# Moving the expert choice and ranking of a four-layer transformer kernel into later stages and under the expert blocks, with a re-ordered wide attention stage and fewer idle matmuls

## The chip, the cores and the metric

The kernel runs on one core of one Trainium2 chip. The metric is the device time of one execution in microseconds (us); several executions are timed and their median is given. One more execution is taken with the hardware profiler, and every row in this document comes from it. Below, PE is TensorE, DVE is VectorE, ACT is ScalarE, POOL is GpSimd and SP is the engine that issues most DMA transfers.

## The reference

Eight sequences of 256 tokens with 128 features (2,048 tokens) pass through four layers. Each layer adds a gated attention and a gated feed-forward part to x. Three of the feed-forward parts (in layers 1, 2 and 3) choose experts for every token:

```python
x = x + tanh(g_xattn[0]) * L0_xattn(layernorm(x), ctx, ctx, mask)      # 16 heads of 8
x = x + tanh(g_ffn[0])   * L0_ffn(layernorm(x))                        # three 128x128 products, tanh
x = x + tanh(g_xattn[1]) * L1_xattn(layernorm(x), ctx, mask)           # one head of 128
x = x + tanh(g_ffn[1])   * L1_ffn(layernorm(x))                        # attention, then top 2 of 8 experts
x = x + tanh(g_xattn[2]) * L2_xattn(layernorm(x), ctx, mask)           # 16 heads of 64, plus a gated feed-forward
x = x + tanh(g_ffn[2])   * L2_ffn(layernorm(x))                        # rope attention, then top 2 of 8 experts
x = x + tanh(g_xattn[3]) * L3_xattn(layernorm(x), ctx, ctx, mask)      # 16 heads of 8
x = x + tanh(g_ffn[3])   * L3_ffn(layernorm(x))                        # nearest of 8 centroids, 1 expert
...
probs = softmax(t @ w_gate)
tw, ti = top_k(probs, 2)
tw = tw / sum(tw)
for e in range(8):
    we = sum(where(ti == e, tw, 0))
    out = out + we * (gelu(t @ w1[e] + b1[e]) @ w2[e] + b2[e])
```

A token's result needs only the experts that it chose, so the kernel computes those alone.

## The kernel before

**Tiles, pairs and streams.** x stays on the chip, features on the 128 partitions. The tokens form four *pairs* of 512 (pair 0 to 3). Pairs 0 and 2 belong to stream 0, pairs 1 and 3 to stream 1; each stream has its own work tiles and four PSUM banks (SA, SB, TP, OY). For each engine a generator per stream issues a few instructions and yields; `weave` takes a step of the one stream and a step of the other in turn. The order on each engine is thus fixed by where the yields stand, and an empty slot is a bare yield (`idle`). Pairs 0 and 1 run side by side, then pairs 2 and 3.

**Stages.** There are three stages, each followed by an expert loop. Stage 1 holds layer 0 (the first `heads` block, then the small feed-forward), layer 1's attention and the attention of its feed-forward part (the second heads block). Stage 2 starts with a combine of the experts' results and holds layer 2: the wide attention (`wide`, once for each tile j=0,1 of a pair) and a heads block with rope. Stage 3 combines and holds layer 3's heads block. Each pair ends its stage with `route`: a norm, the expert logits (`route_pe`, L1106 or L1110), and on DVE in `route_dve` a copy of the logits (L1181), the largest values (L1183), the gap of the two (L1186), their indices (L1188, L1190), the one-hot picks (L1194) and the weights (L1200 to L1202), after which L1205 signals `route_done`.

**Ranking.** Tokens are then sorted by expert into blocks of 128. A *group* is two pairs: group 0 is pairs 0 and 1, group 1 is pairs 2 and 3. When the odd pair has routed, `prep_pe` and `prep_dve` rank the group: DVE sums the picks (`msum`, L1226, L1229), PE forms running counts over partitions and slots in nine matmuls (L1214, seven of L1216, L1217), and DVE turns them into each token's place (`posi`) and each block's expert (`ebi`, L1251), which signals `prepared`. In code, the count is

```python
pe.matmul(r3, before[:, :], msum[:, :, :], start=True, stop=False)
for j in range(1, GS):
    pe.matmul(r3[:, :, j:GS], ones[:, :], msum[:, :, 0:GS - j], start=False, stop=(j == GS - 1))
pe.matmul(s.SA[:, 0:NE], ones[:, :], mred[:, :], start=True, stop=True).then_inc(ranked, 1)
```

`dispatch` on POOL waits for `prepared` and scatters the group's token rows to memory by indirect DMA (L1264), 16 transfers for a group in stages 1 and 2 and 8 in stage 3. SP loads the sorted blocks back.

**What waits.** The next pair's PE work (`rest_pe`, L1360) waits for `route_done` of the pair before it on its stream; pair 3 waits for group 0's ranks as well; ACT, DVE and POOL leave two empty slots there (`catch_up`, `PREP`). The expert loop (`moe_pe`, `moe_act`, `moe_dve`, `moe_sp`) starts after both groups are ranked, and works through 46, 46 and 30 blocks: DVE copies a block's weights (L1739), PE multiplies up (L1668), DVE and ACT form the product (L1750, L1756, L1708), PE multiplies down (L1680), DVE adds or copies (L1766, L1768). In stage 1 SP's `after_first` also waits for `route_done` of all pairs before it loads the experts' second bias (L1855), which the loop needs.

**Norms.** `norm_pe` centres x (L306), takes the mean square (L317) and spreads the root (L326). For stream 1 it also issues `keep_warm` (L287), matmuls on constants whose result nobody reads: eight after the centring (`WARM_CENTRE`) and eight after the mean square.

**The wide stage.** `wide_pe` runs per tile j: the queries (L871), keys and values, then six rounds k with scores (L908), hidden products of the gated feed-forward (L936, L937), transposes (L923), the weighting (L929), and, into bank SB, the output projection of four units (`project`, L943) and four shrinking products (`shrink`, L948).

## Time and profile before

| | |
|---|---|
| three timed executions | median 1189.8 us, 1186.27 to 1193.26 |
| the profiled execution, its own time | 1191.29 us |
| its span, first to last instruction | 1189.2 us |
| mean granted TensorE clock | 0.896 of full speed |
| PE busy | 1023.4 us, 86% of the span |
| PE's weight loads | 857.8 us, 72% |
| DVE busy | 688.9 us, 58% |
| ACT busy | 441.7 us, 37% |
| POOL busy | 375.9 us, 32% |

Busy times overlap: engines work side by side, and a weight load lies under the matmul before it. The page gives the granted clock and the busy shares in tenths; 9 is nine tenths or more, and a granted clock of 0.50 is 1.2 GHz of 2.4 GHz. Matmuls are pipelined and their ends are modelled, so a row's duration can reach past the start of the next row.

### The profile page before, as it was taken

Reading aid. Unit: us, or ns where it says so; the run is one execution under the profiler, and the core shown is the slowest. Engines: PE = TensorE matmul, PEld = TensorE weight load, DVE = VectorE, ACT = ScalarE, POOL = GpSimd, SP = SyncE. Lnnn points to the kernel's source line nnn. Section 1 sums busy time; section 2 is a strip of 40 time slices with the busy share of each in tenths; the row PEclk is TensorE's granted clock in tenths of the full one; section 3 lists DMA queues with packets and bytes.
Section 4 is the critical chain, followed back from the end, with each engine's and each line's share of the span. In section 5 each row is a group of like instructions: output and inputs, shape, how many; then the busy total and the mean of one; then the engine's idle time right before and its main releaser. Section 6 shows DMA issues by size and latency. Waiting matters only on the chain.

```text
span 1189.2 us, 25265 instructions
## 1 busy us (share of the span) xinstructions
PE 1023.4 (86%) x9782; PEld 857.8 (72%) x9782; DVE 688.9 (58%) x1574; ACT 441.7 (37%) x969; POOL 375.9 (32%) x328
## 2 busy tenths in 40 slices
PE   7988889889699896979878898988799989899794
PEld 5756767667599875867566776747799867768783
DVE  5646646556666649392754848366565556364462
ACT  4634526345243324241432333334233254153230
POOL 3022243220513345122324411232504274343222
PEclk9988969989799989988887998989799999597697
DMA  9100001000523240000000100000123130010132
GB/s 350 58 1 1 2 12 45 1 1 2 165 82 90 54 180 15 5 1 1 2 1 18 36 1 1 1 1 2 58 61 96 51 123 17 3 36 1 45 87 74
DMA packets 54035, 52.95 MB, mean 45 GB/s; under 512 B 6816, under 2 KB 49312, under 8 KB 53024
## 3 DMA queue, kind: packets, MB, share of 16 engines
q1 hardware_dynamic: 48800, 40.85, 10.6%
q0 software_dynamic: 5120, 10.50, 3.0%
q8 instruction: 81, 1.33, 0.5%
q14 instruction: 34, 0.28, 0.1%
HBM read 34.02 MB, written 17.30 MB: 43 GB/s over the span
## 4 chain that ended last, share of the span: by engine, by line
PE 70%; DVE 18%; POOL 5%; issue 4%; DMA 1%; ACT 1%; SPq 0%; DVEq 0%; POOLq 0%
PE bank L1668 12%; PE bank L1680 7%; PE bank L506 6%; PE bank L493 4%; PE bank L306 4%; PE bank L287 4%; POOL small L363 3%; PE bank L480 3%; PE bank L326 3%; PE bank L871 3%; PE bank L317 2%; DVE probs L1055 2%; PE bank L943 2%; DVE mx L688 2%; PE bank L471 2%
## 5 line engine op out<-in xcount | busy, mean ns | idle before, releaser
L363 POOL TENSOR_TENSOR small<-small,neghalf 128x4 f32<-128x4 f32 x56 | 56.2, 1019 | 381.0 <-DVE small L386 250.5
L1668 PE MATMUL bank<-xTs,qx 128*128 128x128 f32 x1160 | 161.2, 287 | 10.0 <-DVE qx L1739 6.3
L1668 PEld LDWEIGHTS bank<-xTs,qx 128*128 128x128 f32 x1160 | 144.4, 198 | 22.1 <-issue 17.0
L1290 POOL DMA_INDIRECT yg<-ybuf,posi x80 | 78.8, 985 | 181.8 <-DMA ybuf<-otx 155.5
L688 DVE TENSOR_REDUCE mx<-bank 128x8 f32<-128x512 f32 x128 | 88.1, 689 | 51.6 <-PE bank L480 49.4
L1680 PE MATMUL bank<-wmoe,otx 128*128 x764 | 106.6, 277 | 4.4 <-DVE otx L1768 3.0
L1264 POOL DMA_INDIRECT xbuf<-rows,posi x80 | 80.5, 1007 | 66.8 <-DVE ebi L1251 39.0
L592 ACT ACTIVATE probs<-probs 128x512 f32<-128x512 f32 x128 | 74.6, 624 | 68.7 <-DVE probs L691 68.7
L1680 PEld LDWEIGHTS bank<-wmoe,otx 128*128 128x128 f32 x764 | 95.1, 192 | 5.9 <-issue 5.5
L588 ACT ACTIVATE probsT<-bank 128x512 f32<-128x512 f32 x128 | 73.1, 596 | 61.2 <-PE bank L493 58.8
L1739 DVE COPY qx<-wmoe 128x512 f32 (+1 forms) x122 | 63.9, 524 | 38.0 <-issue 29.0
L506 PEld LDWEIGHTS bank<-vblk,probsT 128*64 128x64 f32 x2048 | 67.5, 137 | 25.0 <-issue 17.9
L691 DVE TENSOR_TENSOR probs<-bank,mx 128x512 f32<-128x512 f32 x128 | 82.5, 686 | 2.2
L493 PE MATMUL bank<-csb,probs 128*128 128x128 f32 x512 | 75.8, 280 | 5.1 <-ACT probs L592 5.1
L1149 POOL TENSOR_TENSOR probs<-probs,mx 128x512 f32<-128x512 f32 x32 | 38.0, 1209 | 128.6 <-DVE mx L1070 128.6
L506 PE MATMUL bank<-vblk,probsT 128*64 128x18 f32 x2048 | 77.0, 213 | 0.0
L287 PE MATMUL bank<-warm_x,warm_w 128*128 128x224 bf16 x480 | 70.3, 266 | 0.0
L1756 DVE TENSOR_TENSOR otx<-otx,bank 128x384 f32<-128x384 f32 (+1 forms) x76 | 38.1, 501 | 48.7 <-ACT otx L1708 39.6
L1708 ACT ACTIVATE otx<-bank 128x384 f32<-128x384 f32 (+1 forms) x76 | 34.1, 448 | 82.2 <-PE bank L1668 82.2
L344 ACT ACTIVATE probs<-bank 128x256 f32<-128x256 f32 x80 | 30.7, 383 | 90.1 <-PE bank L306 87.9
L326 PE MATMUL bank<-csb,small 128*128 128x128 f32 x224 | 46.3, 361 | 20.2 <-POOL small L363 20.2
L493 PEld LDWEIGHTS bank<-csb,probs 128*128 128x128 f32 x512 | 55.3, 140 | 9.0 <-ACT probs L592 7.0
(267 smaller groups left out, 1987.2 us busy)
## 6 DMA issues: line engine op xcount, KB each, us to landing
ybuf<-otx SPq DMA_DIRECT2D x122, 64.0 KB
xblk<-xbuf SPq DMA_DIRECT2D x26, 256.0 KB
wmoe<-in_w_moe SPq DMA_DIRECT2D x3, 2048.0 KB, 9.5
wmoe<-in_w_moe SPq DMA_DIRECT2D x1, 3072.0 KB, 10.1
xbuf<-otx SPq DMA_DIRECT2D x2, 1472.0 KB, 20.5
wmoe<-in_w_moe SPq DMA_DIRECT2D x1, 1536.0 KB, 14.6
xbuf<-rows,posi POOLq DMA_INDIRECT x80, 2.3
yg<-ybuf,posi POOLq DMA_INDIRECT x80
```

Of the source, the lines that this page charges most:

```text
L287: nc.tensor.matmul(s.OY[:, 16 * VCOLS:], warm_w[:, :], warm_x[:, :], start=True, stop=True, skip_group_check=True)
L326: mm = pe.transpose(bank[:, i * P:(i + 1) * P], s.col(1)[:, at + i:at + i + 1].to_broadcast([P, P]), C("ident"))
L363: g.tensor_tensor(s.col(1)[:, at:at + PC], s.col(0)[:, at:at + PC], neghalf[:, 0:PC], ALU.pow)\
L493: mm = pe.transpose(TP[:, b * P:(b + 1) * P], s.probs[:, k % 2, b * P:(b + 1) * P], C("ident"))
L506: mm = pe.matmul(OY[b2 * SEQ:(b2 + 1) * SEQ, at:at + VCOLS], s.probsT[:, k % 2, q:q + SEQ], s.vblk[:, BT * tile + 2 * i + b2, 2 * g + hp, ...
L592: a.activation(s.probs[:, k % 2, :], s.probs[:, k % 2, :], ACT.Exp).then_inc(*c.give("exped"))
L688: link(c, dve.tensor_reduce(s.mx[:, k % 2, :], by_head((s.SA, s.SB)[k % 2][:, :]), AX.X, ALU.max))
L691: dve.tensor_tensor(by_head(s.probs[:, k % 2, :]), by_head((s.SA, s.SB)[k % 2][:, :]), s.mx[:, k % 2, :].unsqueeze(2).to_broadcast([P, 8, ...
L1264: nc.gpsimd.indirect_dma_start(xbuf[g].ap(), bass.IndirectOffsetOnAxis(ap=posi[g][:, k * GS + i:k * GS + i + 1], axis=0), rows[g][:, i, :] ...
L1290: nc.gpsimd.indirect_dma_start(yg[:, p % 2, k, i, :], None, ybuf[g].ap(), bass.IndirectOffsetOnAxis(ap=posi[g][:, j:j + 1], axis=0)).then_ ...
L1668: mm = pe.matmul(U[half][:, ch * P:(ch + 1) * P], w[:, 0:P], xTs[:, na % 3, :], start=True, stop=True)
L1680: mm = pe.matmul(YB[:, 0:P], aT[:, na % 3, ch * P:(ch + 1) * P], wmoe[:, bass.ds(e * (H * P) + at, P)], start=(ch == 0), stop=(ch == H - 1))
```

## The change

It has four parts.

1. `WARM_CENTRE` goes from 8 to 0: 336 idle matmuls instead of 480.
2. **Group 0's choice and ranking.** `route_dve` of pairs 0 and 1 only copies the logits, which signals `logits`; PE, SP and the expert loop wait for that in place of `route_done`. The rest (`best`, `chosen`, `prep_dve`) becomes a generator, `behind_first`, whose steps are taken by the DVE of pairs 2 and 3: inside the first heads block in stages 1 and 3, inside the wide stage in stage 2. `prep_pe` for group 0 is issued inside the same block of pair 3, in bank TP (SB in stage 2), and POOL starts `dispatch` of group 0 in pair 3's last heads block instead of after pair 1.
3. **Group 1's** `chosen` and `prep_dve` are stepped through `behind_second` inside the expert loop, one step an iteration, with `prep_pe` at iteration 4, 4 and 2 in the free columns of bank YB; its scatter follows. `prep_pe` has three matmuls instead of nine, and `prep_dve` has three more prefix sums (`msum2`, `msum4`, `upto_slot`) and one copy of the counts (`ranks`).
4. **The wide stage.** Chunk 0 of the hidden products moves ahead of the rounds and the others one slot forward; the shrinking products and projections are gathered in bank SA in rounds 2 to 5, instead of in SB in rounds 4 and 5. In `heads`, the mask product of bank SA is issued a step before its scores (`forbid`).

```diff
-WARM_CENTRE, WARM_MEAN, WARM_PROJ, WARM_HEADS = 8, 8, 3, (1, 2, 3)
+WARM_CENTRE, WARM_MEAN, WARM_PROJ, WARM_HEADS = 0, 8, 3, (1, 2, 3)
...
@@ heads_pe
+                if j == 1 and ranked_for is not None:
+                    prep_pe(TP, 0, *ranked_for)
+                    pe.wait_ge(ranks_taken, NG * ranked_for[0] + ranked_for[1] + 1)
                 if j >= 1:
                     transposes(2 * j - 1)
...
+                if j < ROUNDS - 1:
+                    pe.wait_ge(*c.next("shifted"))
+                    forbid(SA, (j + 1) // 2)
...
@@ heads_dve
             for j in range(ROUNDS + 1):
-                if behind is not None:
-                    next(behind, None)
-                yield from idle(2)
+                for _ in range(2):
+                    if behind is not None:
+                        next(behind, None)
+                    yield
                 if j < ROUNDS:
                     maximum(2 * j)
+                if j == 1 and behind is not None:
+                    next(behind, None)
                 yield
...
@@ wide_pe
             for k in range(6):
                 if k == 0:
                     scores(0)
                 elif k == 1:
-                    hidden(1)
+                    hidden(2)
                 else:
                     weigh(k - 2)
                 yield
-                if k == 1:
+                if k == 0:
+                    hidden(1)
+                elif k == 1:
                     scores(1)
-                elif k < 4:
-                    hidden(k)
+                elif k == 2:
+                    hidden(3)
+                    pe.wait_ge(*c.next("big_added"))
+                    shrink(0)
+                    shrink(1)
+                elif k == 3:
+                    shrink(2)
+                    project(0)
                 elif k == 4:
-                    pe.wait_ge(*c.next("big_added"))
-                    pe.wait_ge(*c.next("big_added"))
-                    project(0)
-                    for ch in range(3):
-                        shrink(ch)
+                    pe.wait_ge(*c.next("big_hidden_done"))
+                    shrink(3)
+                    project(1)
                 else:
                     project(2)
-                    pe.wait_ge(*c.next("big_hidden_done"))
-                    shrink(3)
                 yield
                 if 1 <= k < 5:
                     transposes(k - 1)
                 elif k == 5:
+                    pe.wait_ge(*c.next("big_added"))
+                    if ranked_for is not None:
+                        prep_pe(SB, 0, *ranked_for)
                     pe.wait_ge(*c.next("contextT_taken"))
                     project(3).then_inc(*c.give("projected"))
...
@@ route_dve
             dve.wait_ge(*c.next("projected"))
-            link(c, dve.tensor_copy(s.lg[:, :, :].rearrange("p s e -> p (s e)"), s.OY[:, 0:PC * NE]))
+            dve.tensor_copy(s.lg[:, :, :].rearrange("p s e -> p (s e)"), s.OY[:, 0:PC * NE])\
+               .then_inc(*c.give("logits"))
+            if p >= 2:
+                best(s, c, l)
...
+        def behind_first(s, c, l, p):
+
+            best(s, c, l)
+            yield
+            yield from chosen(s, c, l, p)
+            if p == 1:
+                yield from prep_dve(s, c, l, 0)
...
-        def prep_pe(s, c, l, g):
+        def prep_pe(bank, at, l, g):
             pe = nc.tensor
             pe.wait_ge(counted, NG * l + g + 1)
-            pe.wait_ge(s.sems["route_done"], NG * l + g + 1)
-            r3 = s.SB[:, 0:NE * GS].rearrange("p (e s) -> p e s", e=NE)
-            pe.matmul(r3, before[:, :], msum[:, :, :], start=True, stop=False)
-            for j in range(1, GS):
-                pe.matmul(r3[:, :, j:GS], ones[:, :], msum[:, :, 0:GS - j], start=False, stop=(j == GS - 1))
-            pe.matmul(s.SA[:, 0:NE], ones[:, :], mred[:, :], start=True, stop=True).then_inc(ranked, 1)
...
+            r3 = bank[:, at:at + NE * GS].rearrange("p (e s) -> p e s", e=NE)
+            pe.matmul(r3, notbefore[:, :], msum[:, :, 1:], start=True, stop=False, skip_group_check=True)
+            pe.matmul(r3, ones[:, :], upto_slot[:, :, :], start=False, stop=True, skip_group_check=True)
+            pe.matmul(bank[:, at + NE * GS:at + NE * GS + NE], ones[:, :], upto_slot[:, :, GS - 1], start=True,
+                      stop=True, skip_group_check=True).then_inc(ranked, 1)
...
         def rest_pe(s, c, l, p):
             if p >= 2:
                 nc.tensor.wait_ge(*c.next("token_rows_taken"))
-                nc.tensor.wait_ge(*c.next("route_done"))
-            if p == NPAIR - 1:
-                nc.tensor.wait_ge(ranks_taken, NG * l + 1)
+                nc.tensor.wait_ge(*c.next("logits"))
...
         def lane_pool(s, c, l, extra):
-                if p % 2 == 1:
-                    yield from idle(PREP)
-                    if p < NPAIR - 1:
-                        extra.append(dispatch(l, p // 2))
+                begin = (lambda: extra.append(dispatch(l, 0))) if p == NPAIR - 1 else None
+                yield from (a1_pool, a2_pool, a3_pool)[l](s, c, p, begin)
...
+        RANK_AT = (4, 4, 2)
         def moe_pe(l, cs):
-                pe.wait_ge(*c.next("route_done"))
-            pe.wait_ge(ranks_taken, NG * l + NG)
+                pe.wait_ge(*c.next("logits"))
...
+                if it == RANK_AT[l]:
+                    prep_pe(YB, 2 * P, l, 1)
...
         def moe_dve(l, cs):
+            rest = behind_second(l, cs)
...
+                if it == RANK_AT[l]:
+                    next(rest)
                 if 0 <= it - 1:
                     down(it - 1)
+                if it >= -1:
+                    next(rest, None)
...
                 def after_first():
                     for p in range(NPAIR):
-                        sp.wait_ge(streams[p % 2].sems["route_done"], p // 2 + 1)
+                        sp.wait_ge(streams[p % 2].sems["logits"], p // 2 + 1)
```

How the change moves instructions stands below at three places; a row gives the line, the operation, what is written from what, and the count. Lines are those of the kernel the rows belong to. First, PE between pairs 0, 1 and pairs 2, 3 of stage 1, before:

```order
L1106 MATMUL bank<-vsb,xn 128x8 x4
L306 MATMUL bank<-xs,csb 128x256 x2
L1214 MATMUL bank<-msum,before 128x64
L1216 MATMUL bank<-msum,ones 128x8x7
L1216 MATMUL bank<-msum,ones 128x8x6
L1216 MATMUL bank<-msum,ones 128x8x5
L1216 MATMUL bank<-msum,ones 128x8x4
L1216 MATMUL bank<-msum,ones 128x8x3
L1216 MATMUL bank<-msum,ones 128x8x2
L1216 MATMUL bank<-msum,ones 128x8
L1217 MATMUL bank<-mred,ones 128x8
L317 MATMUL bank<-csb,probs 128x1 x4
```

And the same place in the changed kernel, where L1148 are the logits, L309 the centring, L320 the mean square and L290 the idle matmuls:

```order
L1148 MATMUL bank<-vsb,xn 128x8 x4
L1140 MATMUL bank<-csb,xn 128x128 x4
L1148 MATMUL bank<-vsb,xn 128x8 x4
L309 MATMUL bank<-xs,csb 128x256 x4
L320 MATMUL bank<-csb,probs 128x1 x8
L290 MATMUL bank<-warm_x,warm_w 128x224 x8
L329 MATMUL bank<-csb,small 128x128 x8
L444 MATMUL bank<-ctxs,w_early 128x256
L445 MATMUL bank<-un,w_early 128x512
L444 MATMUL bank<-ctxs,w_early 128x256
```

The nine counting matmuls are gone from this place, and the two streams' norms stand in one row each.

Second, PE at the end of the wide stage of a pair of tiles, before (L943 projects, L948 shrinks, L923 transposes, L929 weighs):

```order
L943 MATMUL bank<-otx,w_mid 128x256 x2
L948 MATMUL bank<-qx,w_early 128x256 x3
L943 MATMUL bank<-otx,w_mid 128x256 x2
L948 MATMUL bank<-qx,w_early 128x256 x3
L923 MATMUL bank<-csb,probs 128x128 x8
L943 MATMUL bank<-otx,w_mid 128x256 x4
L929 MATMUL bank<-probsT,vdiag 128x128 x8
L943 MATMUL bank<-otx,w_mid 128x256 x2
L948 MATMUL bank<-qx,w_early 128x256
L943 MATMUL bank<-otx,w_mid 128x256 x2
L948 MATMUL bank<-qx,w_early 128x256
L943 MATMUL bank<-otx,w_mid 128x256 x4
```

In the changed kernel (L967 projects, L972 shrinks, L954 transposes, L960 weighs):

```order
L967 MATMUL bank<-otx,w_mid 128x256 x2
L972 MATMUL bank<-qx,w_early 128x256
L967 MATMUL bank<-otx,w_mid 128x256 x2
L954 MATMUL bank<-csb,probs 128x128 x8
L960 MATMUL bank<-probsT,vdiag 128x128 x8
L972 MATMUL bank<-qx,w_early 128x256
L967 MATMUL bank<-otx,w_mid 128x256 x2
L972 MATMUL bank<-qx,w_early 128x256
L967 MATMUL bank<-otx,w_mid 128x256 x2
L954 MATMUL bank<-csb,probs 128x128 x8
L960 MATMUL bank<-probsT,vdiag 128x128 x8
L967 MATMUL bank<-otx,w_mid 128x256 x8
```

All shrinking products and half of the projections now stand ahead of the last weighting (the last L960), the first five matmuls of each stream ahead of the last but one as well.

Third, DVE at the end of stage 1 and the start of the expert loop, before (L1238 to L1251 are the last part of the ranking, L1736 and L1739 fetch the first block's expert and weights):

```order
L1238 TENSOR_TENSOR base<-endb,nbf 128x8
L1239 SCALAR_TENSOR_TENSOR rk<-base,bank 128x64
L1244 TENSOR_TENSOR prod<-pick,rk 128x64 x2
L1246 TENSOR_REDUCE posf<-prod 128x16
L1247 CAST posi<-posf 128x16
L1248 TENSOR_TENSOR cmpb<-endb,iota 128x184
L1250 TENSOR_REDUCE ebf<-cmpb 128x23
L1251 TENSOR_SCALAR ebi<-ebf 128x23
L1736 TENSOR_LOAD ebi
L1736 ISA x2
L1739 ISA
L1739 COPY qx<-wmoe 128x512
```

In the changed kernel (L1241 is the gap, L1805 and L1808 fetch a block's expert and weights, L1819 is the product, L1248 finds the indices):

```order
L1241 TENSOR_TENSOR gap<-top 128x4
L1805 TENSOR_LOAD ebi
L1805 ISA x2
L1808 ISA
L1808 COPY qx<-wmoe 128x512
L1805 TENSOR_LOAD ebi
L1805 ISA x2
L1808 ISA
L1808 COPY qx<-wmoe 128x512
L1819 ISA
L1819 TENSOR_TENSOR otx<-bank,vsb 128x512
L1248 MAX_INDEX topi<-top,lg 128x8 x4
```

The expert loop's first weights now follow the gap directly, and the indices come after the first products.

## Rows read from the trace of the kernel before

**Rows 1.** The page: the chain's shares by engine.

```profile
PE 70%; DVE 18%; POOL 5%; issue 4%; DMA 1%; ACT 1%; SPq 0%; DVEq 0%; POOLq 0%
```

**Rows 2.** Windows: stretch, length; busy PE, PEld, DVE, ACT, POOL (instructions); granted clock, DMA share, GB/s.

```profile
147.06:169.23 22.17, 15.52 (x67) 13.80 (x67) 9.39 (x57) 3.05 (x10) 7.19 (x7) 0.55 0.01 4
219.89:226.47 6.58, 6.29 (x49) 5.46 (x49) 1.76 (x4) 2.78 (x9) 2.53 (x3) 1.00 0.00 0
301.13:316.21 15.08, 4.92 (x20) 4.31 (x21) 8.56 (x54) 2.25 (x5) 2.97 (x4) 0.56 0.49 112
615.25:646.65 31.40, 20.61 (x92) 17.13 (x92) 13.24 (x57) 5.48 (x17) 9.23 (x9) 0.64 0.01 5
...
416.83:432.71 15.88, 13.43 (x73) 12.04 (x74) 4.45 (x11) 5.28 (x16) 7.12 (x8) 0.79 0.78 311
...
829.96:844.06 14.10, 4.92 (x20) 4.30 (x21) 8.43 (x46) 1.90 (x4) 3.15 (x3) 0.57 0.00 0
1022.09:1042.79 20.70, 16.01 (x75) 13.67 (x75) 8.70 (x42) 2.64 (x8) 6.16 (x6) 0.56 0.02 6
...
949.77:960.00 10.23, 8.23 (x57) 6.98 (x57) 3.43 (x9) 2.64 (x8) 4.92 (x5) 0.91 0.84 327
...
1104.02:1115.04 11.02, 4.94 (x22) 4.32 (x21) 5.42 (x34) 1.17 (x3) 0.90 (x1) 0.50 0.00 0
```

**Rows 3.** PE's timeline, middle of stage 1: start, duration, what, idle before.

```profile
152.25 2.05 PE L306 MATMUL bank<-xs,csb 128*128 128x256 f32 x4 [5.19 <-issue]
...
154.41 3.10 PE L1216 MATMUL bank<-msum,ones 128*128 128x56 f32 x14
```

**Rows 4.** Windows: a first heads block of pairs 2, 3; the loops after stages 1, 2.

```profile
169.23:211.00 41.77, 39.48 (x588) 28.35 (x588) 28.56 (x47) 23.23 (x44) 19.31 (x18) 0.95 0.12 38
...
316.21:417.00 100.79, 95.98 (x781) 90.48 (x782) 65.80 (x137) 36.23 (x90) 36.48 (x35) 0.98 0.32 99
844.06:947.00 102.94, 101.48 (x861) 99.01 (x861) 60.71 (x135) 34.69 (x91) 39.24 (x36) 0.98 0.26 74
```

**Rows 5.** Windows as in rows 2: four wide rounds of pairs 0, 1, then the tail.

```profile
442.20:476.60 34.40, 25.19 (x227) 21.80 (x227) 31.58 (x56) 14.78 (x28) 17.39 (x16) 0.96 0.05 15
476.60:491.20 14.60, 14.60 (x84) 13.24 (x83) 1.62 (x4) 3.33 (x6) 5.14 (x4) 0.99 0.02 6
```

**Rows 6.** DVE's timeline, ends of stages 1 and 2.

```profile
300.37 1.11 DVE L1186 TENSOR_TENSOR gap<-top 128x4 f32<-128x4 f32 x1
...
829.35 0.17 DVE L1186 TENSOR_TENSOR gap<-top 128x4 f32<-128x4 f32 x1
...
843.40 0.56 DVE L1739 COPY qx<-wmoe 128x768 f32 x1 [0.65 <-DVE ebi L1251]
```

**Rows 7.** The chain that ended last, end of stage 1: start, duration, what.

```profile
306.32 0.03 SPq L1852
...
309.62 4.93 DMA probs<-in_vecs
```

**Rows 8.** PE's timeline in that tail.

```profile
478.34 1.46 PE L948 MATMUL bank<-qx,w_early 128*128 128x256 f32 x6
```

**Rows 9.** Timeline of PE and ACT, a norm with idle matmuls.

```profile
211.47 1.68 ACT L344 ACTIVATE probs<-bank 128x256 f32<-128x256 f32 x4 [1.22 <-PE bank L306]
212.56 0.93 PE L287 MATMUL bank<-warm_x,warm_w 128*128 128x224 bf16 x8
213.33 1.86 PE L317 MATMUL bank<-csb,probs 128*128 128x1 f32 x16
```

**Rows 10.** DVE's timeline in the first of these loops.

```profile
342.28 0.43 DVE L1739 COPY qx<-wmoe 128x512 f32 x1 [0.47 <-issue]
```

**Rows 11.** The page: scatter transfers on POOL; busy, mean ns; idle before.

```profile
L1264 POOL DMA_INDIRECT xbuf<-rows,posi x80 | 80.5, 1007 | 66.8 <-DVE ebi L1251 39.0
```

**Rows 12.** Windows as in rows 2: layer 1 attention, a waiting PE and what follows.

```profile
232.00:236.00 4.00, 1.49 (x24) 1.01 (x19) 3.72 (x12) 1.85 (x5) 0.00 (x0) 1.00 0.01 4
238.00:244.00 6.00, 6.00 (x23) 3.59 (x21) 1.50 (x2) 1.31 (x4) 0.00 (x0) 0.50 0.00 0
```

254 lines of the change are left out of this document (146 added, 108 removed).

## Prediction

> **What bounds the kernel now.** I read the page first. The chain that ended last runs 70% over PE and 18% over DVE [rows 1], so time is won where PE has nothing to do, or where what it does can lie elsewhere. The windows show where. At the middle and the end of each stage PE is idle and its clock is near 0.5: these are the six places where experts are chosen and tokens ranked. In the middle of stage 1 PE is busy 15.52 of 22.17 us at 0.55; at the end of stage 1 4.92 of 15.08, at the end of stage 2 4.92 of 14.10, at the end of stage 3 4.94 of 11.02 at 0.50 [rows 2]. The timeline shows the order there: the centring (L306) of the next pair starts after 5.19 us of idleness, and the seven L1216 take 3.10 us ahead of the norm's other matmuls [rows 3]. The expert loops and the wide stage's tail are the opposite: PE is busy 95.98 of 100.79 us [rows 4] and 14.60 of 14.60 [rows 5].
>
> **The six places.** The change leaves only a copy of the logits between PE's logits and its next work. For each place I take a stretch that already looks as it will.
> - Middle of stage 1: from the last logits to the first product of the next block 22.17 us. The same norm between two blocks of that stage takes 6.58 us at a clock of 1.00 [rows 2]. Gain 15.6.
> - Middle of stage 2: 31.40 us up to the first query, with combine, norm, ranking. Where nothing is ranked, at the start of the stage, the stretch from the combine to the first query takes 15.88 us [rows 2]. Gain 15.5.
> - Middle of stage 3: 20.70 us up to the heads block, against 10.23 from the combine on at the stage's start [rows 2]. Gain 10.5.
> - End of stage 2: the last expert number is ready at 842.75, the weight copy's 843.40 less the 0.65 of idleness before it, and the first up product starts at 844.06: 1.3 us [rows 2, 6]. With the logits at 829.96, copied and compared by about 831.2, the first up product comes at 832.5. Gain 11.5.
> - End of stage 3: likewise from 1104.02 to 1106 instead of 1115.04 [rows 2]. Gain 9.0.
> - End of stage 1 is limited by something else. SP's loads of the second bias start at 306.32, when `route_done` is given, and the last of the eight is issued at 309.62 and takes 4.93 us [rows 7]; PE then starts 1.7 us later at 316.21. With `logits` in its place they start when the second stream's logits are copied. DVE reaches that copy only after the gap at 300.37, 1.11 us long [rows 6], so at 301.7: 4.6 us earlier. Gain 4.6 and no more, as the bias transfers remain.
>
> Sum 66.7. One bound is the idle time alone, without what the half clock costs: 6.65 + 10.79 + 4.69 in the three middles plus 10.16 + 9.18 + 6.08 at the ends [rows 2], 47.6 together with all of it removed; the other is 66.7 with the loop's start after stage 1 freed as well, 73.
>
> **The wide tail.** After the four rounds that DVE paces (31.58 of 34.40 us busy) PE alone is busy for 14.60 us [rows 5]. By the order, three of the four shrinking products and one projection (two matmuls) of each stream leave it for earlier rounds: 10 matmuls. Three of them take 1.46 us [rows 8], 0.49 each; 84 records in 14.60 us, two to a matmul, give 0.35 [rows 5]. At 0.43 the tail loses 4.3 us for each tile. They go into rounds in which PE has 9 us idle in 34 [rows 5], so they cost nothing while DVE paces. Against that stands the first hidden product ahead of the rounds: four matmuls at 0.43, 1.7 us, that nothing hides at first, and DVE's work on it. It saves DVE a like step in round 3, so I charge 1 of the 4.3. Two tiles for each of the two times two pairs are four tails of 3.3 us, 13 in all; 0 to 17 by the bounds. If DVE's rounds lengthen instead, the cover is gone and it is near 0.
>
> **Fewer idle matmuls.** 144 go, eight in each of 18 norms of stream 1. Eight occupy PE from 212.56 to 213.33, 0.77 us [rows 9]: 13.9 in all if each were on the path. ACT's squares end at 213.15 [rows 9], so the stream-0 half of the mean square could start at once and the other half 0.2 us before it does now. I take 8; the lower end is 0 where the squares come later, and below 0 by the clock rival.
>
> **The clock at the loop's entries.** PE's 4.92 us of work at 0.56 [rows 2] would take 2.8 at 1.00. Three entries give 0 to 6; I take 4.
>
> **Costs.** (a) The three counting matmuls now stand in pair 3's blocks, with a wait for DVE's sums and one for the copied counts. Fourteen records of L1216 take 3.10 us [rows 3], so six take 1.3; with half a microsecond of waiting 1.8 each time, 5.4. The ends are 1.3 and, if DVE is a whole step late, some 4 each. (b) DVE's nine steps in the heads block share it with softmax work; in the block behind the middle of stage 1 DVE is busy 28.56 of 41.77 us that PE fills with 39.48 [rows 4], so most is covered: 1.8, from 0 to 6. (c) Group 1's choice and ranking move under the expert loop. At the three ends DVE is busy 8.56, 8.43 and 5.42 us [rows 2], nearly all of it such work; with the added sums and copy about 8.3, 8.3 and 7.1 move. The loops have DVE busy 65.80 of 100.79 and 60.71 of 102.94, but what lies between is partly DVE's own sequencer, 0.47 us ahead of a weight copy [rows 10], and each step stands ahead of the next block's weights that PE waits for. I let 5, 2 and 4 leak, 11; the ends are 0 and all of it, 24. (d) Group 1's scatter starts only after its ranking, seven blocks or some 16 us into the loop at 2.2 us a block (100.79 over 46 [rows 4]). Its 16 transfers of 1.01 us [rows 11], taken as 1.3 with what lies between them, end some 37 us after the loop began, and group 1's first block is due after 23 blocks, 50 us: safe after stages 1 and 2. After stage 3 ranking and eight transfers end at some 25 us; 30 blocks and the last combine share the 74 us behind 1115.04, so a block takes about 1.7 and the 16th is due at 25.5. That is close: 3, from 0 to 10. (e) Group 0's scatter moves into pair 3's last block, where POOL has room (its transfers of the old place did not bound PE); 0, as are the mask products moved a step ahead.
>
> **Sum.** 66.7 + 13 + 8 + 4 - 5.4 - 1.8 - 11 - 3 = 70.5. From the profiled execution's 1191.3 that gives 1120.8; its median of three stands 1.5 lower, so the forecast is **1119.3 us**. With each term moved by half its way to either end, most of them independent, the forecast's own range is 1104 to 1136.
>
> **The clock, weighed.** In layer 1's attention PE was busy 1.49 of 4.00 us while the clock still stood at 1.00; the 6.00 us that followed ran at 0.50 though PE was busy throughout [rows 12]. Such a hole could now open where the eight idle matmuls were. In rows the place is tight: the norm stretch has PE busy 6.29 of 6.58 us at 1.00 [rows 2], and without the eight still (6.29 - 0.77) of (6.58 - 0.77), 95%. The Trainium skill, "TensorE: Matmul & The Clock Gate", section "What's actually happening", says that the throttled state is the default and that activity releases it; by that, taking idle matmuls out can only cost clock, never gain it. By that rule the term would be negative at every norm, and the trace agrees with it in [rows 12] but not in the norm's own row. I keep +8.
>
> **Rivals.**
> 1. *The ranking under the loop lands on the path.* All of (c) leaks, 24 instead of 11, the scatter is late by 10 and not 3, and the counting matmuls hold PE 4 each instead of 1.8; the DVE rows of (c) speak for it, the busy shares of [rows 4] against. 13 + 7 + 7 = 27 worse, with a little of the wide tail: about 1150.
> 2. *Everything is hidden.* Costs shrink to 4, the wide tail gives 17 and the idle matmuls 13.9: 1119.3 - 17 - 4 - 6 = about 1092. For it speaks that PE is the only engine near full.
> 3. *The clock falls at the norms, mildly.* If each of the 18 norms runs 6 us at half clock, as the stretch of [rows 12] did, each loses 3.0: 54 lost and the 8 not won, about 1181.
> 4. *The same, deeper: slower than before.* The whole gain without the 8 is 62.5. If the hole left by the eight matmuls lets the clock fall so that the half clock reaches into the PE-bound heads block behind the norm, 18 norms outweigh that from 62.5/18 = 3.5 us each, 7 us at half clock; measurably from 7.6. At 9 us each, 81 lost, it would be about 1208. Against it: the norm row at 1.00 with little slack, and the second eight idle matmuls that stay.
> 5. *The change doesn't do what it says:* PE still waits for the second stream's DVE at the six places. The order shows no such instruction between, so it gets little.
>
> **How the numbers follow.** Forecast 0.60, rival 1 0.19, rival 2 0.13, rival 3 0.04, rival 4 0.03, rival 5 0.01 (near 1185). The range reaches from rival 2 to rival 1, 1092 to 1152. A measurement of this kernel can tell some 0.5%, 6 us, from no change. All cases but rivals 4 and 5 are faster by more: 0.95 with part of rival 5; within 0.02, slower 0.03.
>
> **What would show it.** Right: in the middle of stage 1 6 to 8 us between the last logits and the next block's first product, at a clock over 0.9; first up products 2 to 3 us after the last logits in stages 2 and 3 but some 10 in stage 1; a wide tail of about 10 us; expert loops longer by no more than 5 us. Wrong: loops longer by over 8 us, PE waiting in them for weights or for sorted blocks, a granted clock below 0.9 over the whole, or norms that run at 0.5. On its own the clock should rise from 0.896 to about 0.95.

## The result and the profile after

The changed kernel takes 1133.0 us (median of four runs, 1132.4 to 1134.9) against 1188.0 for the kernel before, timed beside it: a ratio of 0.953 with a 95% interval of 0.950 to 0.957. The forecast was 1119.3, with a range of 1092 to 1152. The profiled execution took 1134.91 us by its own time, 56.4 less than the 1191.29 of before, where the sum had said 70.5.

The page of the changed kernel: busy time of the engines, the clock, and the chain's shares (in rows 1 for the kernel before).

```profile
PE 980.0 (86%) x9566; PEld 819.1 (72%) x9566; DVE 689.8 (61%) x1583; ACT 441.4 (39%) x969; POOL 374.1 (33%) x328
...
PEclk9997989989799989999898999989999999796986
...
PE 65%; DVE 21%; POOL 5%; issue 5%; ACT 1%; DMA 1%; DVEq 1%; SPq 0%; POOLq 0%; ACTq 0%
```

PE is as full as it was, 86%, but the chain leans more on DVE, 21% after 18%. DVE's busy time is unchanged (689.8 after 688.9): its ranking was not removed but laid beside PE's work.

Next the windows of the changed kernel, columns as in rows 2. The first six are the six places, the next two the first heads blocks of pairs 2 and 3 in stages 1 and 3, the last three the expert loops.

```profile
145.95:151.49 5.54, 5.22 (x41) 4.69 (x41) 1.20 (x4) 2.64 (x8) 4.12 (x5) 1.00 0.00 0
286.33:297.26 10.93, 0.78 (x2) 0.35 (x3) 1.92 (x8) 2.14 (x5) 1.53 (x2) 0.59 0.75 174
595.43:610.03 14.60, 11.87 (x72) 10.42 (x72) 4.71 (x12) 5.28 (x16) 4.88 (x5) 0.85 0.00 1
787.26:789.96 2.70, 0.63 (x3) 0.30 (x3) 2.07 (x8) 1.25 (x4) 2.18 (x2) 1.00 0.00 0
969.02:978.71 9.69, 9.37 (x50) 7.99 (x49) 3.71 (x10) 2.64 (x8) 2.98 (x3) 0.68 0.01 2
1044.45:1046.64 2.19, 0.93 (x4) 0.40 (x3) 0.99 (x6) 0.53 (x2) 0.00 (x0) 0.50 0.00 0
151.49:197.47 45.98, 40.73 (x594) 29.83 (x593) 39.12 (x105) 24.07 (x46) 6.33 (x4) 0.93 0.01 2
978.71:1023.89 45.18, 40.92 (x594) 29.75 (x594) 36.89 (x92) 23.66 (x44) 13.73 (x12) 0.93 0.04 13
297.26:404.31 107.05, 98.15 (x787) 91.47 (x787) 70.45 (x184) 36.23 (x90) 37.77 (x36) 0.98 0.30 91
789.96:901.31 111.35, 104.64 (x878) 100.31 (x879) 67.23 (x184) 35.21 (x91) 39.86 (x36) 0.98 0.24 69
1046.64:1114.30 67.66, 55.99 (x394) 50.74 (x394) 36.11 (x127) 20.35 (x60) 15.89 (x16) 0.90 0.23 66
```

In the kernel before, the first heads block of pairs 2 and 3 in stage 3 and the loops after stages 2 and 3, up to the first product of the combine, were

```profile
1042.79:1082.68 39.89, 37.60 (x589) 27.58 (x588) 28.29 (x46) 23.24 (x44) 11.01 (x9) 1.00 0.08 25
...
844.06:949.77 105.71, 103.27 (x873) 100.43 (x873) 61.30 (x137) 34.69 (x91) 39.24 (x36) 0.98 0.26 73
1115.04:1170.43 55.39, 51.55 (x389) 46.40 (x389) 31.42 (x89) 19.70 (x59) 14.78 (x16) 0.97 0.29 81
```

The six places shrank as forecast [rows 2]; the loops and the two heads blocks [rows 4] grew. Cutting the span at the same instructions on PE's timeline in both traces (last logits, first product of a heads block, first query, first up product, first product of the combine) gives the balance, in us:

| stretch | before | after | difference |
|---|---|---|---|
| six places together | 114.3 | 45.7 | -68.6 |
| stage 1, pairs 0, 1, heads block to last logits | 132.9 | 129.3 | -3.6 |
| stage 1, pairs 2, 3 | 131.9 | 134.8 | +2.9 |
| stage 2, pairs 0, 1, first query to last logits | 182.5 | 176.4 | -6.2 |
| stage 2, pairs 2, 3 | 183.5 | 177.2 | -6.3 |
| stage 3, pairs 0, 1, heads block to last logits | 62.1 | 57.5 | -4.6 |
| stage 3, pairs 2, 3 | 61.2 | 65.7 | +4.5 |
| expert loops 1, 2, 3 | 261.7 | 286.1 | +6.4 +5.6 +12.3 |

The rest is the start of the kernel, 2.5 us longer (it lies between 13.5 and 16.7 us in the kernels below), and the start of stage 2, 1.1 us shorter. So the gain came where it was expected, and 24.3 us of it were given back in the loops. DVE's busy time in the loops rose by 15.3 us (4.7, 5.9 and 4.7), so the loops grew by more than the work that went into them.

What happens in a loop is seen on DVE's timeline, here in the third, at a ranking step (L1302 to L1305).

```profile
1058.91 0.22 DVE L1305 TENSOR_TENSOR t<-upto,nbf 128x64 f32<-128x64 f32 x1
1059.91 0.43 DVE L1808 COPY qx<-wmoe 128x512 f32 x1 [0.78 <-DVE t L1305]
1060.26 0.41 DVE L1825 TENSOR_TENSOR otx<-otx,bank 128x256 f32<-128x256 f32 x1
...
1060.44 1.13 PE L1723 MATMUL bank<-xTs,qx 128*128 128x128 f32 x8 [0.94 <-DVE qx L1808]
```

After the step DVE stands still for 0.78 us, while it fetches the block's expert number (L1805), then it copies the weights. In an undisturbed iteration 0.24 us passed there (the copy at 1069.97). PE stands for 0.94 us until it has these weights, and each step puts itself and this fetch in front of them. The third loop has a second loss.

```profile
1075.62 0.96 POOL L1336 DMA_INDIRECT xbuf<-rows,posi  x1 [0.31 <-issue]
...
1077.87 0.37 SPq L1868 DMA_DIRECT2D xblk<-xbuf  x1
...
1080.87 0.45 PE L1710 MATMUL bank<-csb,xblk 128*128 128x128 f32 x1 [3.07 <-issue]
1081.67 2.05 PE L1723 MATMUL bank<-xTs,qx 128*128 128x128 f32 x8 [0.36 <-ACT xTs L1759]
```

POOL's last scatter starts at 1075.62, SP's load of group 1's first blocks is issued at 1077.87, and PE, which had run out of blocks, stands 3.07 us. The up product that follows takes 2.05 us where its neighbours took 1.13.

### The profile page after: what moved, and what is told of

It reads as the page before. It is cut to its first block, busy times and chain, and to the rows that moved or that the text cites. A ratio compares the mean times of both kernels' runs of the same rounds, so it can differ in the third digit from the quotient of the medians.

```text
span 1133.0 us, 24816 instructions
## 1 busy us (share of the span) xinstructions
PE 980.0 (86%) x9566; PEld 819.1 (72%) x9566; DVE 689.8 (61%) x1583; ACT 441.4 (39%) x969; POOL 374.1 (33%) x328
## 4 chain that ended last, share of the span: by engine, by line
PE 65%; DVE 21%; POOL 5%; issue 5%; ACT 1%; DMA 1%; DVEq 1%; SPq 0%; POOLq 0%; ACTq 0%
PE bank L1723 12%; PE bank L1735 7%; PE bank L513 5%; PE bank L500 4%; PE bank L309 4%; POOL small L368 3%; PE bank L487 3%; DVE mx L706 3%; PE bank L892 3%; PE bank L329 3%; DVE probs L1087 3%; PE bank L290 2%; PE bank L320 2%; PE bank L967 2%; DVE mx L1083 2%
## 5 line engine op out<-in xcount | busy, mean ns | idle before, releaser
L368 POOL TENSOR_TENSOR small<-small,neghalf 128x4 f32<-128x4 f32 x56 | 56.0, 1015 | 284.6 <-DVE small L391 205.2
L1808 DVE COPY qx<-wmoe 128x512 f32 (+1 forms) x122 | 63.6, 522 | 57.6 <-issue 37.4
L513 PEld LDWEIGHTS bank<-vblk,probsT 128*64 128x64 f32 x2048 | 68.6, 139 | 25.6 <-issue 19.1
L500 PE MATMUL bank<-csb,probs 128*128 128x128 f32 x512 | 79.0, 284 | 4.2 <-DVE probs L709 1.8
L500 PEld LDWEIGHTS bank<-csb,probs 128*128 128x128 f32 x512 | 59.0, 144 | 11.2 <-ACT probs L605 3.5
L1772 ACT ACTIVATE otx<-otx 128x512 f32<-128x512 f32 x46 | 29.0, 630 | 74.1 <-DVE otx L1819 72.8
L290 PE MATMUL bank<-warm_x,warm_w 128*128 128x224 bf16 x336 | 53.2, 267 | 0.0
```

The lines of the kernel that those rows point to most:

```text
L290: nc.tensor.matmul(s.OY[:, 16 * VCOLS:], warm_w[:, :], warm_x[:, :], start=True, stop=True, skip_group_check=True)
L368: g.tensor_tensor(s.col(1)[:, at:at + PC], s.col(0)[:, at:at + PC], neghalf[:, 0:PC], ALU.pow)\
L500: mm = pe.transpose(TP[:, b * P:(b + 1) * P], s.probs[:, k % 2, b * P:(b + 1) * P], C("ident"))
L513: mm = pe.matmul(OY[b2 * SEQ:(b2 + 1) * SEQ, at:at + VCOLS], s.probsT[:, k % 2, q:q + SEQ], s.vblk[:, BT * tile + 2 * i + b2, 2 * g + hp, ...
```

## The experiments

All differ from the changed kernel by one edit unless said otherwise, and their medians are to be compared with its 1133.0 us; ratios are to the kernel before, timed beside each (its medians were 1186.0 to 1189.2 us, so a difference of 3 us is near what can be told). The clock of one and the same stretch differs from kernel to kernel; so a stretch is best read in two parts, PE's busy time, which a lower clock lengthens, and the rest, in which PE waits.

**The idle matmuls back.**

```diff
-WARM_CENTRE, WARM_MEAN, WARM_PROJ, WARM_HEADS = 0, 8, 3, (1, 2, 3)
+WARM_CENTRE, WARM_MEAN, WARM_PROJ, WARM_HEADS = 8, 8, 3, (1, 2, 3)
```

> The changed kernel with the eight idle matmuls after the centring back (480 in all), nothing else. Theory: each of the 18 norms carries nearly the whole 0.77 us on the path, since the stretches from centring to the next block are 0.8 us shorter in the changed kernel wherever a norm of one source stands; so 11 to 14 us slower. The prediction's own term says 8 us slower. Clock rival: the idle matmuls keep the clock up, so putting them back costs nothing or wins: 0 to 20 us faster, at a granted clock above 0.927.

1144.9 us (1137.5 to 1146.9), ratio 0.963 [0.956, 0.969]: 11.8 slower, as expected. Windows of this kernel: two norms with the logits between, then the first heads blocks of pairs 2 and 3 in stages 1 and 3.

```profile
139.40:155.60 16.20, 15.16 (x122) 13.67 (x120) 4.84 (x12) 6.47 (x18) 10.16 (x9) 1.00 0.00 1
...
155.56:207.06 51.50, 45.51 (x594) 33.27 (x593) 39.13 (x105) 24.06 (x46) 6.34 (x4) 0.83 0.01 2
...
992.10:1035.50 43.40, 38.28 (x594) 28.64 (x593) 36.75 (x92) 23.67 (x44) 14.13 (x12) 1.00 0.04 14
```

The same two norms take 14.58 us at a clock of 1.00 in the changed kernel; 16.20 is 0.8 for each norm. In these norms the clock did not need the first eight. The direct price is 18 times 0.8, 14.4 us, at most. The rest of the difference lies elsewhere, mostly in the clock, and goes both ways: of the heads blocks, which the edit does not touch, that of stage 1 took 51.50 us at 0.83 here and 45.98 at 0.93 there, that of stage 3 43.40 at 1.00 here and 45.18 at 0.93 there. So 11.8 is not the price of the idle matmuls alone.

**No idle matmuls after the mean square either.**

```diff
-WARM_CENTRE, WARM_MEAN, WARM_PROJ, WARM_HEADS = 0, 8, 3, (1, 2, 3)
+WARM_CENTRE, WARM_MEAN, WARM_PROJ, WARM_HEADS = 0, 0, 3, (1, 2, 3)
```

> The changed kernel without the second eight idle matmuls either, those after the mean square. Theory (as for the first eight: they stand on the path): in a norm POOL's power follows the mean square and PE has to wait for it anyway, 1.6 us after the eight, so they cost nothing and taking them out wins 0 to 4 us if the clock stays, the clock being 0.92 to 0.93. Clock rival: the wait that opens in each norm, some 2 us, lets the granted clock fall, and the kernel is 10 to 40 us slower, at a clock under 0.90.

1152.9 us (1147.5 to 1156.3), ratio 0.973 [0.970, 0.977]: 19.9 slower, as the clock rival said, with a clock of 0.900 to 0.908 where it had said under 0.90. First the windows of this kernel: the same two norms with the logits; a row of PE's timeline, the second centring, stands in the fence after.

```profile
139.86:159.00 19.14, 17.45 (x91) 15.32 (x90) 4.83 (x13) 6.47 (x18) 10.62 (x9) 0.71 0.00 1
```

```profile
151.16 3.70 PE L309 MATMUL bank<-xs,csb 128*128 128x256 f32 x8
```

The stretch has fewer instructions and takes 4.6 us longer, at a clock of 0.71; the eight centring records take 3.70 us and took 1.97 in the changed kernel (at 145.80). With the second eight alone the clock of this stretch holds, without either it falls. Whether it is their place that counts, or only that eight are left in a norm, is not shown: no run kept the first eight and left out the second.

**The wide stage's sums late again.**

```diff
                 elif k == 2:
                     hidden(3)
                     pe.wait_ge(*c.next("big_added"))
-                    shrink(0)
-                    shrink(1)
-                elif k == 3:
-                    shrink(2)
-                    project(0)
                 elif k == 4:
                     pe.wait_ge(*c.next("big_hidden_done"))
+                    for ch in range(3):
+                        shrink(ch)
+                    project(0)
+                    project(1)
+                elif k == 5:
+                    project(2)
                     shrink(3)
-                    project(1)
-                else:
-                    project(2)
```

> The changed kernel with the wide stage's shrinking products 0 to 2 and projection 0 back in the last two rounds (still in bank SA, the hidden products still one slot forward). Theory, from the stretch first query to next centring, which became 3.0 to 3.2 us shorter in each half of stage 2: the early sums won only 1.6 us a tile, so 5 to 8 us slower. Rival, the prediction's price of 4.3 us a tile with another cost beside it that hid part: 13 to 17 us slower.

1154.4 us, ratio 0.971 [0.966, 0.977]: 21.4 slower, more than either theory. Its windows: the two halves of stage 2.

```profile
419.56:606.39 186.83, 158.09 (x1432) 129.18 (x1432) 115.55 (x203) 67.66 (x131) 58.09 (x48) 0.92 0.02 6
621.00:808.01 187.01, 158.33 (x1437) 129.52 (x1436) 125.47 (x265) 66.74 (x133) 54.34 (x47) 0.92 0.03 10
```

Both halves are 10 us longer (176.4 and 177.2 in the changed kernel), at a clock of 0.92 for 0.95. The same matmuls are busy 158.09 us for 153.77, and PE's idle time is 28.7 for 22.6. So the early sums are worth 20 us, 5 a tile, beside hidden products that are issued early; 7.6 of the 20 are PE's busy time, at the lower clock, the rest is waiting.

**The hidden products late again.**

```diff
-            pe.wait_ge(*c.next("big_k_taken"))
-            hidden(0)
             yield
...
                 elif k == 1:
-                    hidden(2)
+                    hidden(1)
...
                 if k == 0:
-                    hidden(1)
+                    hidden(0)
...
                 elif k == 2:
-                    hidden(3)
+                    hidden(2)
...
                 elif k == 3:
+                    hidden(3)
                     shrink(2)
```

with ACT's and DVE's steps on each chunk moved to match, and the wait for `big_k_taken` back ahead of the first scores.

> The changed kernel with the wide stage's hidden products back where the kernel before had them (chunk k in round k, none ahead of the rounds), the sums still gathered early. The sums alone were seen to be worth 10 us in each half of stage 2, while the halves became only 6 shorter, 2 of it from idle matmuls. Theory: the chunk ahead of the rounds costs the 4 to 6 us between: each half falls from 176 to 171 to 173, 6 to 10 us faster. Rival: the early sums need the chunks early (a shrinking product waits for DVE's hidden step of the same round), and the halves grow by 4 to 10 us each, 8 to 20 slower.

1126.5 us, ratio 0.948 [0.944, 0.953]: 6.5 faster. Its windows: the two halves of stage 2.

```profile
419.04:591.43 172.39, 153.47 (x1433) 124.34 (x1433) 115.47 (x203) 67.02 (x131) 58.19 (x48) 0.96 0.02 7
606.04:779.28 173.24, 154.70 (x1437) 125.21 (x1436) 125.34 (x265) 66.18 (x133) 54.40 (x47) 0.95 0.03 10
```

Each half is 4.0 us shorter with PE's busy time as it was: beside the early sums, the chunk ahead of the rounds costs 8 us, in waiting.

**Stage 3 ranked before its loop.**

```diff
-        RANK_AT = (4, 4, 2)
+        RANK_AT = (4, 4, -2)
+        AHEAD = (0, 0, 20)
...
         def moe_dve(l, cs):
+            for _ in range(AHEAD[l]):
+                next(rest, None)
             dve.wait_ge(dma_w["moe"], 32 * (l + 1))
...
-                if it == RANK_AT[l]:
+                if it == RANK_AT[l] and AHEAD[l] == 0:
                     next(rest)
```

> The changed kernel with group 1 of stage 3 ranked before its expert loop, as the kernel before did, with the three counting matmuls; stages 1 and 2 unchanged. Theory: moving it under the loop saved 8.8 us at the end of the stage but made the loop 12.3 us longer, half by the steps and half by group 1's blocks arriving late; back ahead the loop is at 55 to 57 us and the whole 2 to 5 us faster. Rival (only the late blocks lengthen the loop, the steps are covered): the loop falls by about 6 only, and the whole is 2 to 4 us slower.

1127.9 us, ratio 0.950 [0.944, 0.955]: 5.1 faster. Its windows: the end of stage 3, then the loop.

```profile
1042.19:1052.21 10.02, 2.20 (x8) 1.67 (x9) 6.83 (x44) 1.84 (x3) 0.89 (x1) 0.50 0.00 0
1052.21:1108.37 56.16, 52.26 (x389) 47.21 (x389) 32.02 (x89) 19.05 (x58) 14.54 (x16) 0.95 0.28 80
```

The end grows by 7.8 and the loop falls by 11.5: in stage 3 hiding the ranking cost more than the ranking.

**The steps between weights and product.**

```diff
                 if it + 2 < N:
                     weights(it + 2)
+                if it >= -1 and it != RANK_AT[l] and l in (0, 1, 2):
+                    next(rest, None)
                 if 0 <= it + 1 < N:
                     product(it + 1)
                 if it == RANK_AT[l]:
                     next(rest)
                 if 0 <= it - 1:
                     down(it - 1)
-                if it >= -1:
+                if it >= -1 and l not in (0, 1, 2):
                     next(rest, None)
```

The loops are l = 0, 1 and 2, so the old place is no longer used.

> The changed kernel with each ranking step in the expert loops placed between the copy of a block's weights and the product of the block before it, instead of after the last result of an iteration. Theory: a step delays the fetch of the next expert number and its weights, for which PE waits, while DVE stands idle 0.7 to 0.9 us before the product in the loops of stages 2 and 3: the loop of stage 2 falls from 111.4 to 107 or 108 us, that of stage 3 by 2 to 3, that of stage 1 by 0 to 2 (DVE has no idle time there), in all 5 to 8 us faster. Rival (it is the sum of DVE's work, or the counting matmuls on PE, wherever the steps stand): within 1 us of the changed kernel.

1124.0 us, ratio 0.947 [0.942, 0.952]: 9.0 faster. Its windows: the three loops.

```profile
296.17:398.86 102.69, 98.09 (x787) 91.06 (x787) 70.96 (x184) 36.35 (x90) 37.31 (x36) 0.98 0.32 96
783.89:891.81 107.92, 103.81 (x879) 101.08 (x879) 68.91 (x184) 35.82 (x92) 40.59 (x36) 0.98 0.25 72
1037.81:1102.57 64.76, 55.52 (x394) 50.34 (x394) 36.85 (x127) 20.38 (x60) 15.99 (x16) 0.92 0.24 69
```

DVE does as much in the loops as before the edit, yet they lose 4.4, 3.4 and 2.9 us. It is the place of the steps and not their sum; in the first loop too, where I had expected little. (The eight kernels here that leave the first loop alone have it at 104.8 to 107.0 us, so 2 to 4 of its 4.4 are the edit's.) PE's waits for the weights from 296 to 405 us, which holds the first loop (total us, times, longest), in the changed kernel and in this one:

```profile
PE bank L1723 <- DVE qx L1808: 12.8, 9, 8.4
...
PE bank L1723 <- DVE qx L1808: 9.1, 2, 8.2
```

The longest is the wait at the loop's entry; the other eight took 4.4 us together, and one of 0.9 is left.

**The same, and stage 3 in a hurry.** As above, and

```diff
-        RANK_AT = (4, 4, 2)
+        RANK_AT = (4, 4, 1)
...
+                    if l == 2 and it != 0:
+                        next(rest, None)
```

> The changed kernel with the ranking steps between weights and product in all loops, and in stage 3 two steps an iteration with the counting matmuls one iteration earlier. With the steps between alone the loop of stage 3 took 64.8 us. Theory: group 1's blocks arrive late there, and PE stands 3 us and then runs at half clock; ranked two to three iterations (4 to 6 us) earlier they arrive in time, and the loop falls to 58 to 61, 9 us less the doubled steps, so 12 to 15 us faster than the changed kernel. Rival (the late blocks are not what holds the loop): 64 to 66 us, 9 faster as without the hurry.

1118.5 us, ratio 0.943 [0.937, 0.948]: 14.5 faster. Its window: the third loop.

```profile
1035.56:1094.42 58.86, 52.87 (x394) 47.34 (x395) 36.97 (x127) 20.41 (x60) 15.87 (x16) 0.97 0.26 76
```

The loop falls from 64.76 to 58.86, at a clock of 0.97 for 0.92. So the late blocks cost 6 us: PE stands about 3.2 us less and is busy 2.7 us less, at the higher clock.

**Stage 1 ranked before its loop.**

```diff
-        RANK_AT = (4, 4, 2)
+        RANK_AT = (-2, 4, 2)
+        AHEAD = (20, 0, 0)
```

with the loop over `AHEAD[l]` as for stage 3, ahead of the wait for the second bias.

> The changed kernel with group 1 of stage 1 ranked before its expert loop; stages 2 and 3 unchanged. Theory: at the end of stage 1 DVE stands idle 8.8 us until the second bias has landed, so most of the ranking (some 10 us with the counting matmuls) is free there: the wait grows by 1 to 3 us (from 10.9), the loop falls from 107.1 to 100 or 101, 4 to 5 us faster in all. Rival (the loop of stage 1 is longer for another reason than the steps): the loop stays over 105 and the whole is 1 to 3 us slower.

1129.7 us, ratio 0.952 [0.947, 0.956]: 3.3 faster. In the changed kernel DVE's timeline has this row at the end of stage 1:

```profile
296.69 0.43 DVE L1808 COPY qx<-wmoe 128x512 f32 x1 [8.80 <-issue]
```

and the windows of the experiment, end of stage 1 and loop, are

```profile
284.70:296.92 12.22, 2.20 (x8) 1.67 (x9) 8.67 (x55) 2.04 (x4) 1.63 (x3) 0.50 0.76 213
296.92:398.00 101.08, 96.14 (x780) 90.59 (x781) 64.89 (x137) 36.28 (x90) 37.19 (x35) 0.97 0.30 89
```

The idle 8.80 us take the ranking up: the end grows by 1.3, the loop falls by 6.0 (by 4 from the lowest of the kernels that leave it alone).

**The steps later in the heads block.**

```diff
                 for _ in range(2):
-                    if behind is not None:
+                    if behind is not None and not after:
                         next(behind, None)
                     yield
...
                     shifted(2 * j + 1)
+                if after:
+                    next(behind, None)
                 yield
                 if j in (2, 4):
                     normed_context(j // 2 - 1)
+                if after:
+                    next(behind, None)
                 yield
```

with the counting matmuls and DVE's copy of them one round later, for the blocks with ranking only.

> The changed kernel with group 0's ranking steps in the heads blocks of stages 1 and 3 taken after each round's second shift instead of before its first maximum, and the counting matmuls one round later. Theory: the first steps delay the block's first shift, for which PE waits 2.8 and 3.7 us; standing behind it they cost less, and each of the two blocks (46.0 and 45.2 us, 41.6 and 39.9 before) falls by 2 to 3.5 us: 4 to 7 us faster. Rival (the counting matmuls and their wait, or DVE's total, are what lengthens the block): within 1.5 us of the changed kernel.

1134.1 us, ratio 0.953 [0.948, 0.959]: no difference, as the rival said, and the theory falls. The block of stage 3 became 1.9 us shorter (43.3, 1.2 of it PE's busy time at a clock of 0.97 for 0.93), that of stage 1 0.9 longer (46.9). What stage 3 won was lost behind the block, where the first group's scatter then stands: in the norm that follows PE waits 2.89 us for POOL's power (L368), and 0.58 in the changed kernel.

**Pair 0's choice left out in stage 3.**

```diff
         def behind_first(s, c, l, p):
+            if l == 2 and p == 0:
+                c.skip("logits")
+                c.skip("skip_added")
+                return
             best(s, c, l)
```

This kernel leaves out work that the result needs.

> The changed kernel with the choice for pair 0 left out in stage 3 (largest value, index and pick of its 512 tokens; the picks of stage 2 stay in their place), so that only pair 1's choice and the ranking stand in stage 3's first heads block of pairs 2 and 3. Theory: there DVE spends 5.0 us on steps of both pairs before its first maximum, for which PE has the scores ready 2.6 us earlier; with one pair's left out the block falls from 45.2 to 42 to 43 us. Rival (the counting matmuls with their waits, and the later steps, lengthen the block): 44.5 or more.

1128.6 us, ratio 0.948 [0.946, 0.950]. Its window: the block.

```profile
977.00:1019.20 42.20, 39.64 (x594) 29.33 (x594) 33.06 (x78) 23.66 (x44) 13.87 (x12) 0.97 0.05 14
```

42.20 for 45.18. Of these 3.0 us PE's waiting makes up 1.7 (4.26 in the changed kernel, 2.56 here, 2.29 in the kernel before). The other 1.3 is PE's busy time, at a clock of 0.97 for 0.93; with all the steps in place the block took 43.40 us at 1.00 in the first experiment. So one pair's steps explain most of the 2.0 us by which waiting had grown, and not 3.0 of the 5.3 by which the block had grown. The timelines of the changed kernel, DVE, POOL and PE at the block's start, show how.

```profile
984.58 1.66 DVE L1250 CAST topf<-topi 128x32 f32<-128x32 uint32 x1
...
986.95 1.14 DVE L1250 CAST topf<-topi 128x32 f32<-128x32 uint32 x1
988.12 1.42 DVE L706 TENSOR_REDUCE mx<-bank 128x8 f32<-128x512 f32 x2
...
984.31 3.74 POOL L650 TENSOR_TENSOR qx<-qk,csb 128x1024 f32<-128x1024 f32 x2 [3.47 <-ACT qk L591]
...
984.37 1.12 PE L487 MATMUL bank<-qx,qk 32*64 32x256 f32 x32
...
990.33 0.39 PE L463 MATMUL bank<-maskA,identb 128*128 128x512 bf16 x1 [2.82 <-DVE probs L709]
```

PE's scores are done at 985.5, DVE takes its first maximum at 988.1 and PE waits 2.82 us for the shift. Two casts of 32 columns take 1.66 and 1.14 us and end within 0.1 us of POOL's two instructions, where the same cast took 0.18 in the loop (at 1051.04) with POOL idle. At the same place in this experiment DVE and POOL have

```profile
982.59 0.18 DVE L1250 CAST topf<-topi 128x32 f32<-128x32 uint32 x1
983.99 1.42 DVE L706 TENSOR_REDUCE mx<-bank 128x8 f32<-128x512 f32 x2 [1.21 <-PE bank L487]
...
982.73 3.75 POOL L650 TENSOR_TENSOR qx<-qk,csb 128x1024 f32<-128x1024 f32 x2 [3.47 <-ACT qk L591]
```

The one cast that is left starts 0.14 us ahead of POOL's instructions and takes 0.18, and DVE then waits for PE. Of the 2.6 us by which the first maximum came late in the changed kernel, 2.4 are the two casts' extra time. So it is less the amount of DVE's work in the block (36.9 us for 28.3 in the kernel before) than where two small steps met POOL; a run with both pairs' steps and the casts ahead of POOL's instruction was not made.

**The mask product late again.**

```diff
                 else:
                     pe.wait_ge(*c.next("shifted"))
+                    pe.wait_ge(*c.next("shifted"))
+                    forbid(SA, tile)
...
-                if j < ROUNDS - 1:
-                    pe.wait_ge(*c.next("shifted"))
-                    forbid(SA, (j + 1) // 2)
```

> The changed kernel with the heads blocks' mask products of bank SA issued with those of SB again, after both shifts. Theory: the early one is worth nothing measurable in the blocks of pairs 0 and 1, whose time hardly changed, so within 3 us of the changed kernel. Rival, from the rope blocks of stage 2, which became 1.4 us shorter than their two norms explain: up to 1 us in each of ten blocks, 5 to 10 us slower.

1140.5 us, ratio 0.961 [0.959, 0.964]: 7.5 slower, in the rival's range, but not where the rival put it: the two halves of stage 2 with the rope blocks are 0.3 and 1.3 us shorter. Of the waits of PE in this kernel (total us, times, longest) one row stands out:

```profile
PE bank L502 <- ACT probs L604: 11.5, 7, 4.3
```

In the changed kernel the transposes (there L500) waited 1.5 us for ACT, but there the mask product (L463) waited 10.1 us for DVE's shift, and 3.3 here: the wait has mostly moved from the mask product to the transposes. The stretches of stage 1 grow by 3.8 and 3.6 us and that of pairs 0, 1 in stage 3 by 1.7, while that of pairs 2, 3 falls by 2.9. In the three that grow PE waits 0.3 to 0.5 us longer each; the rest is PE's busy time at a lower clock. So the early mask saves 1 to 2 us of waiting, and whether it has to do with the clock these runs don't show.

**What won, in one kernel.** The changed kernel with stage 1 ranked ahead (`RANK_AT = (-2, 4, 1)`, `AHEAD = (20, 0, 0)`), the steps between weights and product, two an iteration in stage 3, and the hidden products late, each by the diffs above.

> All that won, in one kernel: the changed kernel with group 1 of stage 1 ranked ahead of its loop, the steps of stage 2's loop between weights and product, those of stage 3 there too, two an iteration and the counting matmuls an iteration earlier, and the hidden products of the wide stage back in rounds 0 to 3. Theory: the parts touch different stretches and add up: loop 1 and its entry 5 us less, loop 2 4 less, loop 3 9 less, the halves of stage 2 4 less each, 26 in all, so 1104 to 1112 us. Rival (a shorter stretch only moves a wait to the next, or the clock falls where PE had been kept busy): under 15 us faster than the changed kernel, 1118 or more.

1110.6 us (1108.9 to 1116.9), ratio 0.936 [0.934, 0.939], faster than both kernels: 22.4 us less than the changed one, of 26 forecast. Its windows: the three loops.

```profile
298.84:399.25 100.41, 95.88 (x781) 90.41 (x781) 64.76 (x137) 36.28 (x90) 36.79 (x35) 0.97 0.30 90
781.62:888.47 106.85, 103.70 (x879) 100.39 (x879) 68.57 (x184) 35.29 (x91) 40.14 (x36) 0.98 0.25 72
1036.44:1096.25 59.81, 53.22 (x394) 47.89 (x395) 37.19 (x127) 20.43 (x60) 16.04 (x16) 0.96 0.26 75
```

The loops are 19 us shorter together than in the changed kernel and the halves of stage 2 8.0, while the end of stage 1 is 2.7 longer. The rival had said under 15 us, and is out.

## Why the prediction was right, and where it was not

- **The six places.** 68.6 us measured, 66.7 forecast. Taking for each a stretch that already looked as it would look afterwards hit every one within 1.1 us. Two of them, the middles of stages 1 and 3, hold a norm whose eight idle matmuls went, so 1.5 of the 68.6 belong to that term. The end of stage 1 won 4.2 of the 4.6, as its limit, the bias transfers, was seen: PE's start moved to 297.26, and DVE stood idle for 8.80 us before it.
- **The wide tail.** Forecast 13. The tail itself went from 14 to 10.8 us (464.96, DVE's last step, to 475.76, the next query), close to the 10 of the signs (the prediction's window of 14.60 us reached 0.7 us into the next queries). By the experiments the sums are worth 20 and the chunk ahead of the rounds costs 8, but each was measured with the other part as it is in the changed kernel, so 12 is a difference and not a measured net. The two halves of stage 2 became 12.5 us shorter, of which four norms without idle matmuls are 3.2; that leaves 9.3. The size of the term came out about right, but partly by luck: I charged 1 us a tile for the chunk ahead, and it costs 2, and I priced the sums at 4.3, and they are worth 5. The change also issues the queries in another order, which no run separates.
- **Fewer idle matmuls.** Forecast 8, measured 11.8 with the eight put back; 0.8 for each norm directly, 14.4 at most; the rest lies in stretches that the edit does not touch. Rivals 3 and 4 did not come about: the norms without the first eight run at 1.00. What they feared is real one step on: without the second eight as well the norms ran at 0.71. (The stretch that rival 3 took as its model did not follow directly: in the 2 us between its two windows the clock was still 1.00.) The rule of the Trainium skill that was weighed ("TensorE: Matmul & The Clock Gate", section "What's actually happening"), that activity releases the throttle, agrees with that last run; for the first eight the norm's own row decided, rightly.
- **The clock at the loops' entries.** Forecast 4. The entry of loop 2 runs at 1.00 and that of loop 3 at 0.50; this term cannot be told apart from the places' gain, and no run shows it by itself.
- **(a), (b).** This step failed by size. Against 1.8 for the counting matmuls in each block and 1.8 for all of DVE's steps, the two heads blocks grew by 4.4 and 5.3 us: by 3.0 and 2.0 in PE's waiting, by 1.4 and 3.3 in its busy time, through the counting matmuls and a lower clock (0.93 after 0.95 in the one block, 0.93 after 1.00 in the other). I had read DVE's 28.56 busy of 41.77 us [rows 4] as cover, but the idle part does not lie where the steps stand, and in stage 3 two of the steps met POOL. Leaving out one pair's steps took 1.7 of that block's 2.0 us of added waiting away.
- **(c), (d).** This step failed by size too: 11 and 3 forecast, 24.3 measured (6.4, 5.6, 12.3), between the forecast's 14 and rival 1's 24 and 10. The prediction had named the mechanism, that each step stands ahead of the next weights, and then let only 5, 2 and 4 leak because DVE's idle share looked like room. It also took the loss for a share of the work that moves, 23.7 us, with that as its upper end; DVE's busy time in the loops rose by only 15.3, less than the loops grew. It was the place: ahead of the fetch of the next weights the steps held PE up; between weights and product the same steps cost 10.7 less. Of stage 3's 12.3, 6 are the late blocks, which I had called close and priced at 3: the last transfer was to end some 25 us into the loop, and it starts at 29.0.
- **(e).** The mask products were priced at 0; issued late again they cost 1 to 2 us of waiting, in a kernel 7.5 us slower. The second heads block of stage 1, where the scatter now stands, became 2.0 us longer (40.50 us at a clock of 0.91, 38.54 at 0.97 before) with PE's waiting as it was, 3.5 us; whether the scatter has to do with the clock is not shown.
- **The clock as a whole** rose from 0.896 to 0.927 and not to 0.95.

Forecast and measurement differ by 13.7 us, and the loops explain 10.3 of them. The rest is the balance of errors of both signs: the six places and the idle matmuls gave more than forecast, the heads blocks cost more and the wide stage gave somewhat less. So the measured time lies inside the range partly because errors cancelled, and by the prediction's own signs its part on the loops was wrong: all three grew by more than 5 us, the third by over 8, and PE waited in it for weights and for sorted blocks.

## What to carry over

Work that is moved under another loop costs what stands behind it in the queue, not what the engine's idle share suggests: look for the instruction that the bound engine waits for, and put the moved step right after it. Before moving work into a loop, look for a wait that no one can shorten (here the bias transfer) and fill that first. A copy of data that the loop will need later has a due time; work back from it how early the ranking must be done. And before a longer or shorter stretch is put down to an edit, split it into PE's busy time and its waiting: a change of clock shows in the first.

## What had not been expected

- Eight idle matmuls of a norm cost 0.8 us each time and could go without loss of clock in the norm (1.00); when the other eight went as well, the kernel became 19.9 us slower (0.71 in the norms). Whether the place or the number counts was not tried.
- The same heads block, with the same instructions, ran at 0.83 in one kernel's profile and 0.93 in another's, 51.50 and 45.98 us, though the edit between them does not touch it. An edit of a few us has to be read from its own stretch.
- A cast of 32 columns on DVE took 1.66 and 1.14 us while POOL worked on 1024 columns, and 0.18 when it began 0.14 us ahead of POOL or POOL was idle. The Trainium skill, "SBUF — State Buffer", section "Who interferes with whom", says that the two engines share a pair of ports that one of them holds exclusively; these rows agree, though no run here took POOL's instruction away.
